# A recurrence's block transpose that writes SBUF, and a tanh that reads it there

## The chip, the core and the metric

The kernel runs on one core of a Trainium2 chip. The metric is device time in microseconds, from one launch to its end, as the median of several executions. All inputs and the output are float32 in the device's memory; the kernel is written out engine by engine, with its own semaphores.

## What is computed

The input `x` is 2 x 1024 x 256, with a condition `cond` of 2 x 256. Two blocks follow each other, each with a residual. The first is a hyperbolic transformer block (modulated norm, attention with 16 heads of 16 over 1,024 positions, a feed-forward part of 1,024, Möbius additions). The second is a recurrence over the 1,024 positions, with the condition as its first state:

```python
x = x + _L0_cond_ref(x, cond_1024[:, None, :], ...)      # the transformer block
x = x + _L1_cond_ref(x, cond_1024, L1_cond_Wx, L1_cond_Wh, L1_cond_b)

# inside _L1_cond_ref(x, h0, Wx, Wh, b):
xW = jnp.einsum('ntd,dh->nth', x, Wx) + b
def step(prev_h, xw_t):
    next_h = jnp.tanh(xw_t + prev_h @ Wh)
    return (next_h, next_h)
_, hs = jax.lax.scan(step, h0, jnp.swapaxes(xW, 0, 1))
```

Each step of the recurrence needs the state of the step before, a row of 256 for each of the two sequences.

## The kernel before, in words

The positions are cut into 16 tiles (TILES) of 64 positions (TOK) for both sequences, which fills 128 partitions. A first stage, up to about 281 us, makes queries, keys and values of all tiles (`project`, `prepare` on each engine). The rest is one walk over time slots: `walk` calls `slot(n, t)` on every engine for tile n and position t. A slot holds one step of the recurrence (`rnn_step`), and behind it in each engine's queue a piece of the attention of tile n+2 (`att`) and of the output and feed-forward part of tile n+1 (`post`), as `plan` and the constants above it (lines 88 to 100) set them out. The order on each engine is fixed when the kernel is built, and an engine's queue runs strictly in that order.

A step of the recurrence goes round three engines:

- TensorE (PE), lines 1206 to 1217: 16 matmuls (2 halves of the state by 4 column groups) add the state times `wh` into a PSUM bank `z`, columns 0 to 63. The bank already holds the bias, copied in by VectorE (line 1024, the "bias copy"), and the input's part (`inputs`, L1203). The weights loaded are 16 columns of `hist`, the states of a block of 8 steps (BLK), so a bank serves 8 steps and the two banks of `z_bank` take turns.
- VectorE (DVE), lines 1003 to 1006: when the matmuls of the step are done (semaphore `z_pe_step`), a transpose by blocks of 32 x 32 turns columns 0 to 63 of the bank, so that the state runs down the partitions. It writes columns 64 to 127 of the same bank, and signals `tr_v`.
- ScalarE (ACT), lines 708 to 715: when the transpose is done, the tanh of 4 elements a partition (2 halves x 2 sequences) goes from the bank to the next place of `hist` in SBUF, and signals `h_a`, on which the next step's matmuls wait.

Behind the tanh in ACT's queue stand the exponentials of the attention (L632), mostly one a slot; behind the transpose in DVE's queue stand the vector work of `post` and the copies of `att`; behind the recurrence's matmuls on PE stand the attention's matmuls (L1129, L1142), those of the output and feed-forward part (L1175, L1191), and in some slots a matmul that only keeps PE at work (`keep_clock`, L1075).

The step on DVE and on ACT:

```python
v.transpose(z[:, 64:128], z[:, 0:64]).then_inc(s["tr_v"], 1)                          # L1006

act.wait_ge(s["tr_v"], n * TOK + t + 1)                                               # L712
a.activation(hist[:, :, ROWS * (t + 1):ROWS * (t + 1) + B],
             z[:, 64:128].rearrange("p (c r) -> p c r", c=2)[:, :, B * m:B * m + B],
             ACT.Tanh).then_inc(s["h_a"], 1)
```

Of the kernel before, what the change touches and what calls it, by code (L numbers as in the profile page):

```python
# [25 lines left out]
P = 128  # L26
B, S, D = 2, 1024, 256
# [8 lines left out]
BLK = 8  # L36
# [141 lines left out]
def build(nc, x, cond, w_q, b_q, w_k, b_k, w_v, b_v, w_o, b_o, w_f1, b_f1, w_f2, b_f2, w_ada, b_ada,  # L178
          w_x, w_h, b_h, out):
    with ExitStack() as ctx:  # L180
        def sb(name, shape, dt=F32):
            return ctx.enter_context(nc.sbuf_tensor(name, shape, dt))

        def sem(name):
            return ctx.enter_context(nc.semaphore(name))
# [26 lines left out]
        halves = sb("halves", [P, 2, TILES])  # L212
        hist = sb("hist", [P, 2, (TOK + 1) * ROWS])
        xT = sb("xT", [P, DC, P])
        scal = sb("scal", [P, 40, TILES])
        alpha_all = sb("alpha_all", [P, TILES])
        beta_all = sb("beta_all", [P, TILES])
# [41 lines left out]
        z_bank = bank[0:2]  # L259
# [14 lines left out]
        s = {n: sem(n) for n in names}  # L274
# [256 lines left out]
        def _(act):  # L531
# [175 lines left out]

            def rnn_step(n, t):
                m = t % BLK
                z = z_bank[(t // BLK) % 2]  # L710

                act.wait_ge(s["tr_v"], n * TOK + t + 1)  # L712
                a.activation(hist[:, :, ROWS * (t + 1):ROWS * (t + 1) + B],  # L713
                             z[:, 64:128].rearrange("p (c r) -> p c r", c=2)[:, :, B * m:B * m + B],
                             ACT.Tanh).then_inc(s["h_a"], 1)

            def slot(n, t):
                if isinstance(n, int) and (n, t) == (-1, TOK - 1):
                    act.wait_ge(s["h0_in"], 16 * 2 * QUAD)
                    act.nop().then_inc(s["h_a"], 1)  # L720
                if live(n):
                    rnn_step(n, t)
                parts(n, t, att, post)
# [6 lines left out]
        def _(dve):  # L730
            v = nc.vector
# [271 lines left out]
            def rnn_step(n, t):  # L1003
                z = z_bank[(t // BLK) % 2]
                dve.wait_ge(s["z_pe_step"], n * TOK + t + 1)
                v.transpose(z[:, 64:128], z[:, 0:64]).then_inc(s["tr_v"], 1)  # L1006

            def store(n, hh):

# [16 lines left out]
            def slot(n, t):  # L1026
                if live(n):
                    rnn_step(n, t)
                if live(n) and t % BLK == BIAS and t // BLK + 1 < TOK // BLK:
                    bias(n, t // BLK + 1)  # L1030
                if live(n + 1) and t == FIRST_INPUTS - 1:
                    bias(n + 1, 0)
                if live(n):
                    if t == FLUSH[0] + 3:
                        store(n, 0)
                if t == FLUSH[1] + 3 and (not isinstance(n, int) or 1 <= n <= TILES):
                    store(n - 1, 1)
                parts(n, t, att, post)
                if t == TOK - 1:
                    restart()  # L1040
# [261 lines left out]
```

## Time and profile before

| | us |
|---|---|
| median of 3 runs | 1380.99 |
| lowest, highest | 1378.32, 1384.71 |
| the profiled execution, device time | 1383.51 |
| its span (first to last instruction) | 1381.7 |
| first stage, up to the first transpose of the recurrence | 281.2 |
| from the first to the last transpose (281.2 to 1376.8) | 1095.6 |

In the rows below, PE is TensorE's matmul part and PEld its weight loads, DVE is VectorE, ACT ScalarE, POOL GpSimd. A row names the line of the kernel, the operation, what it writes and reads by the program's names ("bank" is a PSUM bank, the other names lie in SBUF), and the shape, as partitions x elements. The ends of matmuls are modelled; their starts are recorded. Two instructions of DVE or of ACT that follow each other without a wait overlap in the records, so an instruction right behind another reads a little shorter than one that starts on an idle engine.

### The profile page before, as it was taken

What the parts mean: (1) busy time and instruction counts of PE and PEld (TensorE: products, weight loads), DVE (VectorE), ACT (ScalarE), POOL (GpSimd) and SP (SyncE); (2) the same over time, 40 slices, a digit from 0 to 9 for tenths busy, and PEclk for the clock granted to TensorE, in tenths of its full rate; (3) what the DMA queues carried; (4) which work ended last, traced back from release to release, by engine and by line L of the source; (5) the groups of instructions that cost most, each with busy time, mean ns of one, the idle gap of its engine ahead of it and who ended that gap; (6) DMA issues with size and microseconds to landing.
All of it is one profiled execution on the core that took longest, in us unless ns stands there. A gap on an engine that the chain in (4) does not pass through costs nothing.

```text
span 1381.7 us, 73700 instructions
## 1 busy us (share of the span) xinstructions
PE 1225.7 (89%) x33491; PEld 830.0 (60%) x33491; DVE 636.8 (46%) x2405; ACT 657.2 (48%) x2178; POOL 392.4 (28%) x1345
## 2 busy tenths in 40 slices
PE   2788598899999999999999999999999999988887
PEld 0444366666666666666666666666666666654533
DVE  3599802244444444444444444444444444444332
ACT  0355466455555454545454545454545454522211
POOL 2645302332323232323232323231323232323200
PEclk9899889799999999999999999999999999999999
DMA  9000000000000000000000000000000000000000
GB/s 248 1 1 0 1 7 3 2 11 6 14 6 14 6 13 8 12 9 11 9 10 9 11 9 10 9 10 10 10 10 10 10 10 9 9 9 9 5 8 6
DMA packets 15883, 19.57 MB, mean 14 GB/s; under 512 B 3537, under 2 KB 14929, under 8 KB 15570
## 3 DMA queue, kind: packets, MB, share of 16 engines
q1 hardware_dynamic: 13680, 12.07, 3.1%
q8 instruction: 262, 4.29, 1.3%
q10 hardware_dynamic: 1890, 2.79, 0.8%
q14 instruction: 51, 0.42, 0.1%
HBM read 10.66 MB, written 2.10 MB: 9 GB/s over the span
## 4 chain that ended last, share of the span: by engine, by line
PE 56%; DVE 22%; ACT 11%; issue 6%; POOL 4%; DMA 1%; SPq 0%; DVEq 0%; ACTq 0%
PE bank L1214 22%; DVE bank L1006 6%; PE bank L1175 6%; PE bank L1142 6%; PE bank L1129 5%; PE bank L1191 5%; PE bank L1075 4%; ACT hist L713 4%; ACT xp_buf L632 4%; PE bank L1063 3%; POOL scal L377 2%; PE bank L1163 1%; DMA xp_buf<-in_x_dram 1%; DVE work L1015 1%; DVE nw L822 1%
## 5 line engine op out<-in xcount | busy, mean ns | idle before, releaser
L1006 DVE STREAM_TRANSPOSE bank<-bank 128x64 f32<-128x64 f32 x1024 | 271.3, 265 | 588.2 <-PE bank L1214 583.7
L1214 PE MATMUL bank<-wh,hist 128*16 128x64 f32 x16384 | 428.8, 222 | 66.5 <-ACT hist L713 46.1
L713 ACT ACTIVATE hist<-bank 128x4 f32<-128x4 f32 x1024 | 178.3, 174 | 562.1 <-DVE bank L1006 553.6
L1214 PEld LDWEIGHTS bank<-wh,hist 128*16 128x16 f32 x16384 | 249.3, 96 | 250.5 <-ACT hist L713 209.1
L632 ACT ACTIVATE xp_buf<-bank 128x512 f32<-128x512 f32 x512 | 302.2, 594 | 15.5 <-PE bank L1129 13.7
L1142 PE MATMUL bank<-xp_buf,vals 128*17 128x64 f32 x8192 | 232.9, 223 | 0.4 <-ACT xp_buf L632 0.4
L1129 PE MATMUL bank<-qT,kT 96*128 96x64 bf16 x4096 | 210.1, 195 | 16.3 <-ACT xp_buf L632 7.8
L1129 PEld LDWEIGHTS bank<-qT,kT 96*128 96x128 bf16 x4096 | 157.1, 99 | 61.2 <-ACT xp_buf L632 33.9
L1075 PE MATMUL bank<-ident_bf 128*128 128x128 bf16 (+3 forms) x705 | 177.7, 306 | 2.5 <-DVE mod L785 2.5
L1142 PEld LDWEIGHTS bank<-xp_buf,vals 128*17 128x17 f32 x8192 | 138.2, 98 | 27.0 <-issue 3.5
L377 POOL TENSOR_TENSOR scal<-scal,halves 128x1 f32<-128x1 f32 (+1 forms) x210 | 122.1, 582 | 51.4 <-ACT work L696 18.6
L410 POOL TENSOR_TENSOR scal<-scal,tiny 128x1 f32<-128x1 f32 x80 | 15.2, 190 | 395.8 <-DVE scal L924 139.6
L1075 PEld LDWEIGHTS bank<-ident_bf 128*128 128x128 bf16 x705 | 60.9, 99 | 67.8 <-issue 9.7
L1175 PE MATMUL bank<-wf,work 128*128 128x128 f32 x512 | 92.4, 305 | 3.3 <-ACT work L675 3.3
L1191 PE MATMUL bank<-wf,work 128*128 128x256 f32 x256 | 85.3, 416 | 0.0
L1175 PEld LDWEIGHTS bank<-wf,work 128*128 128x128 f32 x512 | 69.0, 196 | 17.2 <-ACT work L675 5.7
L1203 PE MATMUL bank<-wx,xT 128*16 128x64 f32 x2048 | 77.0, 220 | 0.2
L1063 PE MATMUL bank<-ident,work 128*128 128x128 f32 x320 | 65.4, 290 | 1.7 <-DVE work L926 0.5
L510 POOL TENSOR_TENSOR scal<-scal 128x1 f32<-128x1 f32 x16 | 3.1, 193 | 179.3 <-ACT work L683 179.3
L1069 PE MATMUL bank<-ident_bf,stackb 128*96 128x128 bf16 x384 | 30.9, 230 | 25.8 <-DVE stackb L855 24.1
L1089 PE MATMUL bank<-work 128*128 128x512 f32 (+1 forms) x128 | 45.0, 506 | 4.2 <-ACT work L567 4.2
L1203 PEld LDWEIGHTS bank<-wx,xT 128*16 128x16 f32 x2048 | 43.5, 97 | 2.8 <-issue 1.3
(195 smaller groups left out, 1193.8 us busy)
## 6 DMA issues: line engine op xcount, KB each, us to landing
xp_buf<-in_x_dram SPq DMA_DIRECT2D x4, 512.0 KB, 14.0
wf<-in_L_cond_w_f_dram SPq DMA_DIRECT2D x2, 1024.0 KB, 12.9
work<-in_x_dram SPq DMA_DIRECT2D x32, 64.0 KB, 2.2
work<-work SPq DMA_DIRECT2D x16, 128.0 KB, 2.0
out_dram<-work SPq DMA_DIRECT2D x64, 32.0 KB, 2.1
qf<-in_L_cond_w_ada_dram ACTq DMA_DIRECT2D x2, 768.0 KB
bf<-in_L_cond_b_f_dram ACTq DMA_DIRECT2D x1, 512.0 KB, 12.7
work<-in_L_cond_w_q_dram SPq DMA_DIRECT2D x1, 256.0 KB, 16.4
```

What stands on the lines that cost most here:

```text
L377: link(g.tensor_tensor(dst, src, halves[:, half, 0:n], ALU.pow))
L632: a.activation(probs[:, gb % 2, j, :], s_bank[u % 2][:, :], ACT.Exp).then_inc(s["p_a"], 1)
L713: a.activation(hist[:, :, ROWS * (t + 1):ROWS * (t + 1) + B], z[:, 64:128].rearrange("p (c r) -> p c r", c=2)[:, :, B * m:B * m + B], ACT. ...
L1006: v.transpose(z[:, 64:128], z[:, 0:64]).then_inc(s["tr_v"], 1)
L1063: mm = t_.transpose(dst[:, c * P:(c + 1) * P], src[:, c * P:(c + 1) * P], ident[:])
L1075: return t_.matmul(bk[:, P * first:P * last].rearrange("p (a n) -> p a n", a=n), ident_bf[:], ident_bf[:].rearrange("p (a n) -> p a n", a= ...
L1129: mm = t_.matmul(s_bank[u % 2][:, kc * TOK:(kc + 1) * TOK], kT[:, h, b, kc * P:(kc + 1) * P], qT[:, h, b * TOK:(b + 1) * TOK], start=(kc = ...
L1142: mm = t_.matmul(o_bank[32 * j:32 * j + HD + 1, w * TOK:(w + 1) * TOK], vals[:, kc, b, QUAD * g + j, :], probs[:, w % 2, j, kc * TOK:(kc + ...
L1175: mm = t_.matmul(bk[:, o:o + P], aT[:, c, :], wf1[:, c, n * P:(n + 1) * P], start=(c == 0), stop=(c == DC - 1))
L1191: mm = t_.matmul(m_bank[:, 256:512], y1T[:, c, :], wf2[:, c, :], start=(c == 0), stop=(c == FC - 1))
L1203: t_.matmul(dst, xT[:, part, ROWS * k:ROWS * (k + 1)], wx[:, part, cols], start=False, stop=False, skip_group_check=True)
L1214: mm = t_.matmul(z[32 * j:32 * j + ROWS, 0:64], hist[:, c, base:base + ROWS], wh[:, c, 64 * j:64 * j + 64], start=False, stop=(c == 1 and ...
```

## The change

A small buffer `zT` in SBUF (128 partitions x 64 elements) is added. The block transpose of each step writes `zT` instead of columns 64 to 127 of its own bank, and the tanh reads its four elements from `zT`. Nothing else is changed: the number and order of the instructions on each engine and all semaphores are as before. There is one `zT` for all steps; a transpose waits for matmuls that wait for the tanh which read it last. From the added line on, the lines of the changed file have numbers that are higher by one, up to the tanh's step, where a line fewer makes them the same again.

```diff
@@ -212,6 +212,7 @@
         hist = sb("hist", [P, 2, (TOK + 1) * ROWS])
         xT = sb("xT", [P, DC, P])
+        zT = sb("zT", [P, 2, 32])
         scal = sb("scal", [P, 40, TILES])
@@ -707,11 +708,10 @@
             def rnn_step(n, t):
                 m = t % BLK
-                z = z_bank[(t // BLK) % 2]
 
                 act.wait_ge(s["tr_v"], n * TOK + t + 1)
                 a.activation(hist[:, :, ROWS * (t + 1):ROWS * (t + 1) + B],
-                             z[:, 64:128].rearrange("p (c r) -> p c r", c=2)[:, :, B * m:B * m + B],
+                             zT[:, :, B * m:B * m + B],
                              ACT.Tanh).then_inc(s["h_a"], 1)
@@ -1003,7 +1003,7 @@
             def rnn_step(n, t):
                 z = z_bank[(t // BLK) % 2]
                 dve.wait_ge(s["z_pe_step"], n * TOK + t + 1)
-                v.transpose(z[:, 64:128], z[:, 0:64]).then_inc(s["tr_v"], 1)
+                v.transpose(zT[:].rearrange("p c r -> p (c r)"), z[:, 0:64]).then_inc(s["tr_v"], 1)
```

## Rows read from the trace of the kernel before

**Rows 1.** The page, part 1: busy us (share of the span) xinstructions.

```profile
PE 1225.7 (89%) x33491; PEld 830.0 (60%) x33491; DVE 636.8 (46%) x2405; ACT 657.2 (48%) x2178; POOL 392.4 (28%) x1345
```

**Rows 2.** Waits: engine line <- waited for: us in total, times, longest.

```profile
DVE bank L1006 <- PE bank L1214: 583.7, 864, 1.3
ACT hist L713 <- DVE bank L1006: 553.6, 905, 1.4
PEld bank L1214 <- ACT hist L713: 209.1, 596, 1.0
...
PE bank L1214 <- ACT hist L713: 46.1, 159, 0.8
```

**Rows 3.** Chain of waits, one turn of the recurrence: start us, us, what.

```profile
704.49 0.28 DVE bank L1006
704.76 0.02 issue
704.79 0.18 ACT hist L713
704.97 0.04 issue
705.01 0.46 PE bank L1214 x16
...
705.50 0.28 DVE bank L1006
```

**Rows 4.** Windows, both stages: window and length; each engine's busy; PEclk, DMA share, GB/s.

```profile
0.00:281.00 281.00, 205.37 (x2498) 130.69 (x2498) 148.24 (x409) 129.26 (x249) 100.57 (x223) 0.90 0.12 33
281.00:1381.70 1100.70, 1020.37 (x31005) 699.27 (x30993) 488.61 (x1996) 527.94 (x1929) 291.85 (x1123) 1.00 0.03 9
```

**Rows 5.** Timeline, PE late: start us, us, engine line, out<-in xcount [idle before <-releaser].

```profile
741.96 0.70 PE L1191 MATMUL bank<-wf,work 128*128 128x256 f32 x2
...
742.28 0.17 ACT L713 ACTIVATE hist<-bank 128x4 f32<-128x4 f32 x1 [0.40 <-DVE bank L1006]
...
742.59 0.42 PE L1214 MATMUL bank<-wh,hist 128*16 128x64 f32 x16
```

**Rows 6.** Single lines, ACT: ns min/median/max, first to last start us, shape.

```profile
L713 ACT ACTIVATE hist<-bank x1024: 152/174/193, 281.5 to 1377.1; 128x4 f32<-128x4 f32 x171
...
L567 ACT ACTIVATE work<-bank x16: 361/374/384, 46.5 to 148.2; 128x256 f32<-128x256 f32 x16
...
L692 ACT ACTIVATE work<-work x16: 417/417/417, 265.3 to 1294.5; 128x256 f32<-128x256 f32 x16
...
L688 ACT ACTIVATE work<-bank x32: 573/592/597, 257.9 to 1288.6; 128x512 f32<-128x512 f32 x32
...
L679 ACT ACTIVATE work<-work x16: 622/622/631, 256.5 to 1281.3; 128x512 f32<-128x512 f32 x16
...
L661 ACT ACTIVATE scal<-scal x16: 194/195/202, 231.5 to 1254.0; 128x1 f32<-128x1 f32 x16
```

**Rows 7.** Chain of waits, where L983 on DVE releases L692 on ACT.

```profile
744.78 0.02 issue
744.81 0.42 ACT work L692
```

**Rows 8.** Single lines, DVE, with the columns of rows 6.

```profile
L1006 DVE STREAM_TRANSPOSE bank<-bank x1024: 256/265/266, 281.2 to 1376.8; 128x64 f32<-128x64 f32 x171
...
L926 DVE TENSOR_TENSOR work<-bank,fac x16: 399/400/416, 222.8 to 1242.1; 128x256 f32<-128x256 f32 x16
...
L972 DVE TENSOR_TENSOR work<-work,mod x16: 399/400/424, 247.6 to 1272.2; 128x256 f32<-128x256 f32 x16
...
L912 DVE TENSOR_TENSOR nw<-nw x48: 174/174/178, 220.3 to 1240.3; 128x16 f32<-128x16 f32 x48
...
L1024 DVE COPY bank<-bh x128: 186/189/228, 278.3 to 1362.3; 128x64 f32<-128x64 f32 x128
```

**Rows 9.** The page, part 4: shares of the chain that ended last, by line.

```profile
PE bank L1214 22%; DVE bank L1006 6%; PE bank L1175 6%; PE bank L1142 6%; PE bank L1129 5%; PE bank L1191 5%; PE bank L1075 4%; ACT hist L713 4%; ACT xp_buf L632 4%; PE bank L1063 3%; POOL scal L377 2%; PE bank L1163 1%; DMA xp_buf<-in_x_dram 1%; DVE work L1015 1%; DVE nw L822 1%
```

## The prediction

> **What bounds the kernel now.** I read the page first: PE is busy 89% of the span, DVE 46%, ACT 48% [rows 1]. That looks like a TensorE-bound kernel, but busy shares don't say what a step waits for. The second view is the list of waits [rows 2]: the two longest by far are DVE's transpose waiting for the recurrence's matmuls (583.7 us, 864 times) and ACT's tanh waiting for the transpose (553.6 us, 905 times), and PE waits for the tanh on top (209.1 and 46.1 us). These are one loop: matmuls, transpose, tanh, matmuls, 1,024 times in series, from 281.2 us to 1377.1 us. Third, one turn of that loop in the chain of waits [rows 3]: transpose at 704.49, tanh at 704.79, matmuls at 705.01, next transpose at 705.50. That is 1.01 us a turn, made of transpose 0.28, tanh 0.18, matmuls 0.46, and 0.02 to 0.04 between them. The clock is not the matter: the granted clock over the recurrence is 1.00 (the higher level, 2.4 GHz) against 0.90 in the stage before [rows 4].
>
> The number on which all rests is how many of the steps go at the pace of this loop. In each of the 1,023 steps after the first I took the start of the first recurrence matmul less the end of the tanh before it. In 684 steps it is 53 to 56 ns, nearly always 53 or 54: PE was ready and started the moment the tanh's signal arrived; the turn of [rows 3] is such a step. In 27 more it is up to 100 ns, in 211 it lies between 100 and 150 ns, in 101 above that: there PE is still at other work when the tanh is done, as behind the feed-forward matmuls of L1191 [rows 5], where the tanh of 742.28 ends at 742.45 and the matmuls start at 742.59, and a step takes 1.09 us. So 684 steps pay for every nanosecond added to the loop, 27 for a part of it, and 312 have 47 ns or more of slack that swallows it. The mean step agrees: (1376.8 - 281.2) / 1023 = 1.071 us, a mixture of 1.01 and longer.
>
> **The change part by part.** It moves no instruction and adds none; per step the same transpose and the same tanh run in the same place of their queues, with the same semaphores. Two things change: where the transpose writes, and where the tanh reads. The waits stay as they are, and one buffer is enough, since the next transpose waits for matmuls which wait for the tanh that reads it. So nothing new is queued behind anything.
>
> The tanh reads SBUF. It takes 174 ns now, from a bank [rows 6]. The price of the source shows in ACT's other instructions with SBUF as output. At 256 elements, with the engine idle before them (as it is before 997 of the 1,024 tanhs): 384 ns from a bank (the longest of L567; the ones with an idle engine before them are those), 417 ns from SBUF (L692, all 16 alike) [rows 6]. That is +33 ns. At 512 elements, right behind other work: 592 from a bank, 622 from SBUF [rows 6], +30 ns. The difference doesn't grow with the size, so it is a fixed price of the read. The smallest case agrees: a tanh of one element from SBUF takes 195 ns right behind other work [rows 6]; three elements more are 2.5 ns ((622 - 417) / 256 = 0.8 ns each), so 198, or +24 ns as the lower end. I take +33, the one that is measured on an idle engine. The signal's way is not touched: from DVE's end to ACT's start it is 32 to 34 ns for the tanh, which reads a bank, and the same for L653 and L692, which read SBUF (0.02 in the chain, ahead of the tanh of [rows 3] as ahead of L692 [rows 7]).
>
> The transpose writes SBUF. It takes 265 ns now [rows 8]. No row shows a transpose into SBUF, so this is bounded from both sides. First the source is no matter for DVE: a tensor-tensor of 256 elements into SBUF has a median of 400 ns from a bank (L926) and from SBUF (L972) [rows 8]. A small one in SBUF (16 elements, L912) takes 174 ns, and 16 cycles at the slope of about 1.04 ns an element are 17, so 157 ns are fixed. (The slope: L972 takes 424 when it is not right behind other work, and (424 - 174) / 240 = 1.04.) The only plain DVE instruction that writes a bank in the recurrence is the bias copy of 64 elements, at most 228 ns [rows 8], which is what it takes on an idle engine. At one element a slot that is 228 - 67 = 161 fixed, as good as the 157 of SBUF: the destination costs nothing. At two elements a slot it would be 228 - 33 = 195: a write to a bank would cost 34 to 38 ns more than one to SBUF. The transpose itself has 265 - 67 = 198 fixed. If it must take in a block of 32 columns before it can give out the first (a transpose by blocks can hardly do otherwise), 33 ns of this belong to the operation, and 8 ns are left. The first reading leaves almost nothing over and is the nearer one; I take -5 ns for the transpose, with 0 and -41 (198 down to 157) as the ends. On the other side, the copy right behind other work takes 189, 122 fixed, where L972 in the same place takes 400, some 133 fixed: a bank could be 11 ns the cheaper destination, so +11 is the end above.
>
> The sum: +33 - 5 = +28 ns a turn. 684 steps x 28 ns = 19.2 us, the 27 steps with little slack add under 0.5 us, and in the 312 others the slack covers it: 19 us. The profiled execution took 1383.5 us with a span of 1381.7; it would become 1402.5. It stood 2.5 us above the median of the three runs, so against that median of 1381.0 the forecast is 1400.
>
> The Trainium skill, "VectorE: DVE Perf Modes", section "The TRN2 errata", gives ScalarE 224 cycles from SBUF against 172 from PSUM at 1.2 GHz, which is an estimated 43 ns against the 33 of the row; with it the sum would be 684 x 38 ns = 26 us. The row decides.
>
> **The rivals.** (a) The write to SBUF pays the tanh back in part or in full. For it speaks the second reading of the bias copy, and that the transpose reads and writes one bank at once, which no other instruction here does; against it, that the 33 ns of the block's filling are then unexplained. At a transpose of 245 ns, midway between 265 and 265 - 41, it is net +13 ns, 9 us: 1390. At 231 ns (the 34 of the second reading), net -1: 1380, no change.
>
> The Trainium skill's same page, section "Specifications", says that VectorE sits closer to SBUF and ScalarE closer to PSUM; its table in "The three transpose paths" has 311 ns for a 128x128 bf16 block transpose into SBUF, from which an estimated 245 ns for 64 elements would follow; that is the middle of this rival, 1390 again. No row here shows a transpose into SBUF.
>
> (b) Faster than before. The mechanism is a transpose slowed by its own bank: reads and writes of one bank in the same slots. All that it could owe to this is the 198 ns of fixed cost less the 157 ns of a plain instruction, -41. It decides from a transpose below 232 ns on. Net -8 ns on 684 steps is 5.5 us: 1375.5. To be faster by more than 0.5% (6.9 us) it needs 10 ns net, a transpose cheaper than any plain instruction of its size; and PE, whose own work is close behind in many steps, would give less than the full sum. Hence a small chance.
>
> (c) Fewer steps pay. The chain that ended last gives L1006 6% and L713 4% of the span [rows 9], which is 83 us / 0.27 or about 300 transposes. In steps such as that at 707.03 it runs through PE's other work, since PE shows no idle time before the matmuls. If only these 300 steps paid, the sum would be 300 x 28 ns = 8.4 us: 1389.5. Against it: the end of a matmul is modelled, and a start always 53 to 54 ns behind the tanh can't come from PE's own queue.
>
> **How the numbers follow.** Forecast (net 20 to 35 ns, 1394 to 1405): 0.62. Dearer, up to net +44 (1411): 0.05. In between, by (a) in part or by (c), 1387 to 1394: 0.15. No net change, by (a) in full: 0.12. Faster by (b): 0.06. What a measurement of this kernel tells from no change is about 0.5%, 6.9 us, so 1374 to 1388 is "the same". Slower 0.78; same 0.17; faster 0.05. The range leaves out (b) and the dearest end: 1380 to 1408.
>
> **What would show it.** The tanh's mean at 205 to 208 ns (174 now); the transpose's at 258 to 265; the loop's pace in undisturbed steps at 1.035 to 1.045 us; the recurrence longer by 17 to 22 us and the 281 us ahead of it as before; the granted clock still 1.00; steps such as that of [rows 5] still at 1.09 us. Wrong it would be if the transpose falls to 245 ns or less, if the tanh stays below 195, or if the pace rises by the full 28 ns and the recurrence by less than 12 us: then fewer steps pay than I counted.

## The result, and the profile after

| | before | changed |
|---|---|---|
| median of 20 runs each, us | 1381.6 | 1389.1 |
| ratio | | 1.0054, 95% interval 1.0039 to 1.0069 |
| span of the profiled execution, us | 1381.7 | 1384.9 |
| first to last transpose, us | 1095.6 | 1102.4 |

The change costs 7.5 us. Nearly all of it lies in the recurrence, which is 6.8 us longer in the two profiled executions; the stage ahead of it was 3.7 us shorter in the changed one (first transpose at 277.5 instead of 281.2 us). The change doesn't touch that stage, and over all kernels run here the first transpose lies anywhere between 274.5 and 283.1 us, so I compare recurrences by their own length.

Both changed instructions, by their single lines (ns min/median/max, first to last start, shape), against [rows 6] and [rows 8]:

```profile
L713 ACT ACTIVATE hist<-zT x1024: 188/206/209, 277.8 to 1380.2; 128x4 f32<-128x4 f32 x171
...
L1006 DVE STREAM_TRANSPOSE zT<-bank x1024: 241/250/252, 277.5 to 1379.9; 128x64 f32<-128x64 f32 x171
```

The tanh went from 174 to 206 ns, the transpose from 265 to 250. One turn in the chain of waits of the changed kernel (start us, us, what), against [rows 3]:

```profile
704.42 0.26 DVE zT L1006
704.69 0.02 issue
704.71 0.21 ACT hist L713
704.92 0.04 issue
704.97 0.46 PE bank L1214 x16
...
705.45 0.26 DVE zT L1006
```

In this turn nothing but the two durations differs: the signals still take 0.02 and 0.04, the matmuls 0.46. The turn is 1.03 us instead of 1.01; step by step the usual turn went from 1011 to 1027 ns. The list of waits (us in total, times, longest) against [rows 2], and the windows (busy of PE, PEld, DVE, ACT, POOL; granted clock; DMA) against [rows 4]:

```profile
DVE zT L1006 <- PE bank L1214: 606.2, 892, 1.6
ACT hist L713 <- DVE zT L1006: 532.5, 898, 1.6
PEld bank L1214 <- ACT hist L713: 222.9, 659, 1.0
```

```profile
277.00:1384.90 1107.90, 1023.52 (x31011) 699.13 (x31009) 476.55 (x1996) 557.57 (x1929) 293.99 (x1124) 1.00 0.03 9
```

The weight loads wait 13.8 us longer in all for the tanh (222.9 against 209.1); the clock granted over the recurrence is 1.00 as before.

Now the point on which the prediction turned. Each step of the loop, from one transpose's start to the next one's, can be set against the same step of the kernel before, since the order of work is the same in every tile. The 64 slots of a tile fall into four kinds. The table has the change of a slot's median over ten whole tiles (2 to 11), summed over the slots of its kind; it was worked out from the starts and ends of all transposes, tanhs and recurrence matmuls. By "side chain" I mean a row of small operations on GpSimd whose result an instruction in DVE's or ACT's queue waits for, while the loop's transpose or tanh stands behind it in the same queue. A negative number is a slot that got shorter.

| kind of slot | slots | change, ns a tile |
|---|---|---|
| pure: the turn is the loop and nothing else | 32 | +530 |
| late by DVE's own work behind the transpose (8, 14, 52, 56, 57; slot 20 is counted here too, see below) | 6 | -81 |
| late by a wait for a side chain through GpSimd (6, 26, 48) | 3 | -71 |
| PE late: its own work is not done when the tanh is | 23 | -4 |
| sum | 64 | +374 |

Sixteen tiles of 0.374 us are 6.0 us, most of the 6.8. The pure slots pay 16.6 ns each, as the durations say. The late slots of PE pay nothing, as forecast. The nine slots in between give back 152 ns a tile.

Slot 20 is in the wrong row. Its transpose does start 71 ns later behind the matmuls than in a pure slot, but DVE has long been idle by then (0.38 us in the last line; start us, us):

```profile
646.54 0.16 DVE L767 RECIPROCAL scal<-scal 128x1 f32<-128x1 f32 x1
647.09 0.27 DVE L1006 STREAM_TRANSPOSE bank<-bank 128x64 f32<-128x64 f32 x1 [0.38 <-PE bank L1214]
```

It pays like a pure slot and adds +17 ns to the row's -81; what the 71 ns are stays open.

### The profile page after: what moved, and what is told of

Read it like the earlier page. It is cut to its first block, busy times and chain, and to the rows that moved or that the text cites. A ratio compares the mean times of both kernels' runs of the same rounds, so it can differ in the third digit from the quotient of the medians.

```text
span 1384.9 us, 73700 instructions
## 1 busy us (share of the span) xinstructions
PE 1221.8 (88%) x33491; PEld 825.9 (60%) x33491; DVE 624.8 (45%) x2405; ACT 687.0 (50%) x2178; POOL 394.3 (28%) x1345
## 4 chain that ended last, share of the span: by engine, by line
PE 53%; DVE 22%; ACT 13%; issue 6%; POOL 5%; DMA 1%; SPq 0%; DVEq 0%; ACTq 0%; POOLq 0%
PE bank L1214 22%; DVE zT L1006 6%; PE bank L1175 6%; PE bank L1142 6%; PE bank L1191 5%; ACT hist L713 5%; PE bank L1129 5%; ACT xp_buf L633 4%; PE bank L1075 3%; PE bank L1063 2%; POOL scal L378 2%; DMA xp_buf<-in_x_dram 1%; PE bank L1163 1%; DVE nw L822 1%; DVE work L1015 1%
## 5 line engine op out<-in xcount | busy, mean ns | idle before, releaser
L1006 DVE STREAM_TRANSPOSE zT<-bank 128x64 f32<-128x64 f32 x1024 | 255.8, 250 | 607.9 <-PE bank L1214 606.2
L713 ACT ACTIVATE hist<-zT 128x4 f32<-128x4 f32 x1024 | 211.3, 206 | 540.1 <-DVE zT L1006 532.5
L1214 PEld LDWEIGHTS bank<-wh,hist 128*16 128x16 f32 x16384 | 248.8, 96 | 259.3 <-ACT hist L713 222.9
L633 ACT ACTIVATE xp_buf<-bank 128x512 f32<-128x512 f32 x512 | 296.2, 582 | 12.4 <-PE bank L1129 10.6
```

Of the source, the lines that this page charges most:

```text
L633: a.activation(probs[:, gb % 2, j, :], s_bank[u % 2][:, :], ACT.Exp).then_inc(s["p_a"], 1)
L1006: v.transpose(zT[:].rearrange("p c r -> p (c r)"), z[:, 0:64]).then_inc(s["tr_v"], 1)
L1214: mm = t_.matmul(z[32 * j:32 * j + ROWS, 0:64], hist[:, c, base:base + ROWS], wh[:, c, 64 * j:64 * j + 64], start=False, stop=(c == 1 and ...
```

## The experiments

### The price of source and place by itself

Behind the last slot of the kernel before, thirteen DVE instructions of 64 elements and four tanhs were run eight times, each on an idle engine:

```diff
+            z0, z1 = z_bank
+            p0, p1, p2, p3 = (probe[:, k, :] for k in range(4))
+            for _ in range(8):
+                link(v.transpose(z1[:, 64:128], z1[:, 0:64]))     # L1072, own bank
+                link(v.transpose(z0[:, 64:128], z1[:, 0:64]))     # L1073, another bank
+                link(v.transpose(p1, z1[:, 0:64]))                # L1074, bank to SBUF
+                link(v.transpose(p2, p0))                         # L1075, SBUF to SBUF
+                link(v.transpose(z0[:, 64:128], p0))              # L1076, SBUF to bank
+                link(v.tensor_copy(z1[:, 64:128], z1[:, 0:64]))   # L1077, own bank; L1078 to L1081, copies likewise
...
```

> The kernel before, with thirteen small DVE instructions of 64 elements and four ACT tanhs added behind its last slot, eight times each, every one on an idle engine. Measures the disputed cost by itself. Theory P (place: a write to SBUF is cheaper than one to any bank): the transpose out of a bank takes 265 ns into its own bank and 265 into another bank, 250 into SBUF; plain copies and adds show the same 15 ns. Theory O (own bank: reading and writing one bank is what costs): 265 into its own bank, 250 into another bank and 250 into SBUF. The source should not matter to DVE under either (transpose from SBUF into SBUF 250). A copy that takes 33 ns more into a bank than into SBUF, with source in SBUF, means one element at a time there and two in SBUF, not a dear destination. Tanh of 4 elements: 174 from a bank, 206 from SBUF; of 64 elements, 224 and 256.

Single lines of this kernel (ns min/median/max):

```profile
L1072 DVE STREAM_TRANSPOSE bank<-bank x8: 265/265/266, 1377.9 to 1402.7; 128x64 f32<-128x64 f32 x8
...
L1073 DVE STREAM_TRANSPOSE bank<-bank x8: 265/266/266, 1378.2 to 1403.0; 128x64 f32<-128x64 f32 x8
...
L1074 DVE STREAM_TRANSPOSE probe<-bank x8: 249/250/251, 1378.5 to 1403.3; 128x64 f32<-128x64 f32 x8
...
L1075 DVE STREAM_TRANSPOSE probe<-probe x8: 245/245/246, 1378.8 to 1403.6; 128x64 f32<-128x64 f32 x8
...
L1077 DVE COPY bank<-bank x8: 232/233/233, 1379.4 to 1404.1; 128x64 f32<-128x64 f32 x8
...
L1079 DVE COPY probe<-bank x8: 223/224/224, 1379.9 to 1404.7; 128x64 f32<-128x64 f32 x8
...
L1080 DVE COPY probe<-probe x8: 195/195/196, 1380.2 to 1404.9; 128x64 f32<-128x64 f32 x8
...
L1081 DVE COPY bank<-probe x8: 227/228/228, 1380.4 to 1405.2; 128x64 f32<-128x64 f32 x8
...
L1082 DVE TENSOR_TENSOR bank<-bank,probe x8: 231/232/233, 1380.7 to 1405.4; 128x64 f32<-128x64 f32 x8
...
L1084 DVE TENSOR_TENSOR probe<-bank,probe x8: 223/224/225, 1381.2 to 1406.0; 128x64 f32<-128x64 f32 x8
...
L739 ACT ACTIVATE probe<-bank x8: 175/175/175, 1406.4 to 1413.3; 128x4 f32<-128x4 f32 x8
...
L742 ACT ACTIVATE probe<-probe x8: 206/206/206, 1406.6 to 1413.6; 128x4 f32<-128x4 f32 x8
```

The own bank is not the matter: 265 and 266 ns into the own and into another bank. What counts is that the place is SBUF: 250. So theory O falls and P stands, though not to its letter: the plain addition gains 8 ns, not 15 (232 to 224), the plain copy out of a bank 9 (233 to 224), and the transpose from SBUF into SBUF takes 245 ns, not 250. The copy from SBUF takes 33 ns more into a bank than into SBUF (228 against 195). By itself this would fit both readings of the bias copy in the prediction: 64 elements at one every 1.04 ns against half that, or a bank that is dear by 33 ns. But a bank that is dear by 33 ns would show it for the copy out of a bank and for the addition too, and they lose 9 and 8. So the first reading is the right one for the rate, and a small price of the bank is left beside it. The tanh's source costs 31 ns at 4 elements. The Trainium skill, "VectorE: DVE Perf Modes", section "Specifications", has VectorE closer to SBUF and ScalarE closer to PSUM; both signs agree with these rows (VectorE 250 into SBUF against 265 into a bank, ScalarE 206 from SBUF against 175 from a bank).

### Each half of the change alone

The tanh reads SBUF, the transpose stays in its bank. The buffer read is never written by the transpose, so this kernel doesn't compute the recurrence's values; the order and the shapes of all instructions of the loop are those of the changed kernel:

```diff
             def rnn_step(n, t):
...
                 a.activation(hist[:, :, ROWS * (t + 1):ROWS * (t + 1) + B],
-                             z[:, 64:128].rearrange("p (c r) -> p c r", c=2)[:, :, B * m:B * m + B],
+                             zT[:, :, B * m:B * m + B],
```

> Half of the change: the tanh reads a buffer in SBUF that is filled once with 0.25, the transpose still writes its own bank, so the recurrence's values are not computed. The loop gains 32 ns a turn, twice what the full change added (about 16.5). Theory A (nearly every step whose matmuls start right behind the tanh pays, and the slots where the transpose was already held in DVE's queue by a chain through GpSimd give some back): +13 to +17 us on the time. Rival B (only the 300 steps of the chain pay): +9.6 us. Rival C (all 684 steps pay in full, nothing is given back): +22 us. The held transposes (slots 6, 8, 14, 26, 48, 56 of a tile) should start less late than now.

Measured: 1399.3 us, ratio 1.0121, 95% interval 1.0098 to 1.0144, that is +17 us (13.5 to 19.9); the recurrence grew by 15.6 us. That is theory A's size; B (+9.6) is out and C (+22) lies above the interval. Of the slots that A names as held, 6, 26 and 48 were less late; 8, 14 and 56 were not.

The transpose writes SBUF, the tanh reads the bank, which nothing fills any more, so again the recurrence's values are not computed:

```diff
-                v.transpose(z[:, 64:128], z[:, 0:64]).then_inc(s["tr_v"], 1)
+                v.transpose(zT[:].rearrange("p c r -> p (c r)"), z[:, 0:64]).then_inc(s["tr_v"], 1)
```

> The other half: the transpose writes the SBUF buffer, the tanh still reads columns 64 to 127 of the bank, which hold what was there at the start, so the recurrence's values are not computed. The loop loses 15 ns a turn. Theory A: the pure turns go from 1011 to 996 ns and the time falls by 5 to 7 us (ratio 0.995 to 0.996), with the held transposes later by as much as the loop ran ahead. Rival B (300 steps): -4.5 us. Rival D (TensorE's own work is right behind in most steps and takes the gain): under -3 us, with the turns staying above 1003 ns.

Measured: 1372.9 us, ratio 0.9943, 95% interval 0.9920 to 0.9966, by the ratio -7.9 us (-11.1 to -4.7); the recurrence shrank by 7.5 us, and the usual turn went to 996 ns. D falls: PE's own work did not take the gain. B (-4.5) lies just outside the interval; the table below, where all 32 pure slots move, is the better evidence against it. The two halves add up but for 1.3 us: +15.6 - 7.5 = +8.1 us against 6.8 for both. By kind of slot, in ns a tile:

| kind | both | tanh alone | transpose alone |
|---|---|---|---|
| pure (32) | +530 | +1017 | -462 |
| DVE's own work (6) | -81 | +42 | -155 |
| side chain (3) | -71 | -130 | +113 |
| PE late (23) | -4 | +3 | +1 |
| sum | +374 | +932 | -503 |

Taken together the side-chain slots move against the loop: a slower loop finds the chain further on, a faster one waits longer for it. (It is so in each column for slots 6 and 26; slot 48 has +4, -14 and +4.) Slots 8, 14, 56 and 57 don't care for the tanh's 32 ns, and all but 57 get shorter with the transpose; the +42 are slot 20 (+32), which pays as a pure slot does, and slot 52, which becomes a pure one (+15).

### The side chain cut short

In both kernels the power operations of GpSimd in the recurrence's stage (0.58 us each) were replaced by products of constants:

```diff
+                if short[0]:
+                    link(g.tensor_tensor(dst, halves[:, half, 0:n], halves[:, half, 0:n], ALU.mult))
+                else:
+                    link(g.tensor_tensor(dst, src, halves[:, half, 0:n], ALU.pow))
```

> The kernel before, with the power operations of the recurrence's stage on GpSimd (0.58 us each) replaced by products of constants (about 0.19 us), so the side chain through GpSimd is some 0.4 us shorter per power and the norms and Moebius factors are wrong. Theory A (the transposes of slots 6, 14, 26, 48 and 56 of each tile are late because DVE's queue stands still for that chain): those delays go or shrink to what DVE's own work takes, 14 and 26 to nothing, -5 to -9 us in all. Rival (they are late for DVE's own work alone): under -1 us.

Measured: 1374.6 us, ratio 0.9927, 95% interval 0.9898 to 0.9955, which is 6 to 14 us less. The recurrence was 4.4 us shorter: over the whole trace the three side-chain slots lost 7.1 us, and the pure ones grew by 2.7, in single steps that differ from one trace to the next. Slot 6 of one tile on DVE, first in the kernel before, then with the short chain (start us, us):

```profile
700.03 0.27 DVE L1006 STREAM_TRANSPOSE bank<-bank 128x64 f32<-128x64 f32 x1 [0.75 <-PE bank L1214]
700.41 0.48 DVE L942 SCALAR_TENSOR_TENSOR work<-work,scal,mod 128x256 f32<-128x256 f32 x1
700.93 0.42 DVE L946 CUSTOM_DVE_ANT_0 work<-work 128x256 f32<-128x256 f32 x1
701.28 0.08 DVE L946 DVE_READ_ACCUMULATOR2_ANT scal<- 128x1 f32 x1
701.28 0.26 DVE L1006 STREAM_TRANSPOSE bank<-bank 128x64 f32<-128x64 f32 x1
```

```profile
694.13 0.27 DVE L1013 STREAM_TRANSPOSE bank<-bank 128x64 f32<-128x64 f32 x1 [0.74 <-PE bank L1221]
694.30 0.44 DVE L949 SCALAR_TENSOR_TENSOR work<-work,scal,mod 128x256 f32<-128x256 f32 x1
694.78 0.42 DVE L953 CUSTOM_DVE_ANT_0 work<-work 128x256 f32<-128x256 f32 x1
...
695.14 0.27 DVE L1013 STREAM_TRANSPOSE bank<-bank 128x64 f32<-128x64 f32 x1
```

Before, the gate's multiplication starts 0.11 us behind the end of the transpose, because it waits for a factor from GpSimd, and the next transpose comes 1.25 us after the last. With the factor there in time the same work fits into a turn of 1.01. Slots 6, 26 and 48 lost 242, 83 and 191 ns. Slots 14 and 56, which theory A had named too, didn't move (-2 and +1 ns): those are late for DVE's own work.

> The changed kernel with the same shortened chain (norms and Moebius factors wrong in the same way). Theory A: with the chain gone the slots can no longer give anything back, so this stands +9 to +11 us above the kernel before with the short chain (16.5 ns x some 600 steps), against 7 us between the two as they were; in the trace the late transposes change by the transpose's -15 ns or less. Rival (what was given back had another reason): the difference stays at 7 us.

Measured: 1381.7 us, 7.1 us above the kernel before with the short chain; the recurrence 6.9 us longer. In whole the expected 9 to 11 us did not come, and the sum stays where it was, which is what the rival says. By kind, though, the three former side-chain slots now pay (+68 ns a tile instead of -71), and the sum of the medians is some +480 ns a tile instead of +374, 1.7 us more over 16 tiles. What hides that in the whole are, in part, steps in which the 16 matmuls of the recurrence came out stretched: 19 in the trace of the kernel before with the short chain, 8 in that of the changed one. By the starts of the matmuls they cost some 3.9 and 2.4 us. So the side chain's giving back is shown by slot, and is worth 1.5 to 2 us; the interval of the time can't show it.

### Why slot 14 got shorter by 63 ns

It holds -63 of the -81 ns of its kind, more than a transpose that is 15 ns shorter can give. DVE's timeline in this slot, in the kernel before and in the changed one:

```profile
708.53 0.27 DVE L1006 STREAM_TRANSPOSE bank<-bank 128x64 f32<-128x64 f32 x1 [0.75 <-PE bank L1214]
708.83 0.35 DVE L950 TENSOR_SCALAR work<-work,scal 128x256 f32<-128x256 f32 x1
709.22 0.48 DVE L952 SCALAR_TENSOR_TENSOR work<-work,scal 128x256 f32<-128x256 f32 x1
709.62 0.26 DVE L1006 STREAM_TRANSPOSE bank<-bank 128x64 f32<-128x64 f32 x1
```

```profile
708.53 0.25 DVE L1006 STREAM_TRANSPOSE zT<-bank 128x64 f32<-128x64 f32 x1 [0.78 <-PE bank L1214]
708.71 0.31 DVE L950 TENSOR_SCALAR work<-work,scal 128x256 f32<-128x256 f32 x1
709.05 0.48 DVE L952 SCALAR_TENSOR_TENSOR work<-work,scal 128x256 f32<-128x256 f32 x1
709.56 0.25 DVE L1006 STREAM_TRANSPOSE zT<-bank 128x64 f32<-128x64 f32 x1
```

L950 waits for nothing in either. In the changed kernel it starts 75 to 79 ns ahead of the transpose's end in all 15 tiles that have such a slot. In the kernel before it starts 31 or 32 ns behind that end in 14 of them. The Trainium skill, "VectorE: DVE Perf Modes", section "Two Vector instructions with no wait between them", gives a rule that fits: an instruction is held until all before it have ended when its output starts at another quarter of the partitions than the last write into the same memory, or an input at another than the last read from the same memory. The last write into SBUF ahead of slot 14 is the output addition (L1015) in slot 8, at partition 96, as long as the transposes write banks. The trace of the kernel before already has a tile without it: the first, whose slot 8 has no output of an earlier tile to add. There L950 starts 91 ns ahead of the end, though the transpose writes its bank:

```profile
295.98 0.27 DVE L1006 STREAM_TRANSPOSE bank<-bank 128x64 f32<-128x64 f32 x1 [0.75 <-PE bank L1214]
296.15 0.31 DVE L950 TENSOR_SCALAR work<-work,scal 128x256 f32<-128x256 f32 x1
```

The half with the transpose alone agrees (slot 14 lost 94 ns), and so does the half with the tanh alone (-2). The rule was tested further by a one-element copy at partition 0, in both kernels:

```diff
             def slot(n, t):
...
+                if live(n) and t in (10, 54):
+                    v.tensor_copy(spot[:], tiny[:])
                 parts(n, t, att, post)
```

> The kernel before plus a copy of one element from SBUF to SBUF on DVE in slots 10 and 54 of each tile. It answers why slot 14 fell from 1091 to 1027 ns with the change: before, L950 starts 31 ns behind the end of the transpose, after, 78 ns ahead of it. Theory H: an instruction is held until the one before has ended when the last write into SBUF began at another group of 32 partitions than its own; here that was the output addition L1015 (partition 64 or 96), and only the transpose into SBUF (partition 0) changed that, as the one-element copy does too. Then L950 overlaps here as well, slot 14 goes to about 1011, L995 in slot 56 overlaps too and that slot loses some 110 ns: 0.15 to 0.2 us a tile, -2 to -3 us. Rival: what freed L950 was that the instruction ahead of it wrote SBUF rather than a bank; then nothing changes here (within 0.5 us by the trace).

DVE's timeline in slot 14 of the kernel before with that copy:

```profile
707.37 0.27 DVE L1007 STREAM_TRANSPOSE bank<-bank 128x64 f32<-128x64 f32 x1 [0.75 <-PE bank L1217]
707.54 0.31 DVE L951 TENSOR_SCALAR work<-work,scal 128x256 f32<-128x256 f32 x1
707.89 0.48 DVE L953 SCALAR_TENSOR_TENSOR work<-work,scal 128x256 f32<-128x256 f32 x1
708.37 0.27 DVE L1007 STREAM_TRANSPOSE bank<-bank 128x64 f32<-128x64 f32 x1
```

The transpose still writes a bank, and L950 (here L951) overlaps it. Slot 14 went from 1091 to 1010 ns and slot 56 from 1221 to 1125; slot 26, on the side chain, took back 22. Both slots went as the rule has it, and the rival falls. A copy at partition 96, which by the rule would change nothing, was not run. Time: 1380.0 us, ratio 0.9989, 95% interval 0.9971 to 1.0007; the recurrence was 2.5 us shorter by the trace, no difference by the time.

> The changed kernel plus the same two copies. Theory H: slot 14 stays at 1027, since L950 overlaps already; L995 (held still, as its input follows a read at partition 64) overlaps now and slot 56 loses some 110 ns, about -1.5 us against the changed kernel, so +0.3 to +0.5% against the kernel before. Rival: no change in either slot.

Slot 14 stayed at 1027 and slot 56 went from 1205 to 1078 ns, as the rule has it. The recurrence was 3.1 us shorter by the trace than the changed kernel's; the time doesn't show it: 1387.7 us, ratio 1.0060 to the kernel before, 95% interval 1.0036 to 1.0084.

### Attempts at a faster kernel

The output additions hold the next transpose in slot 8. They were spread over two slots:

```diff
-                    if t == FLUSH[0] + 3:
-                        store(n, 0)
+                    if t in (FLUSH[0] + 3, FLUSH[0] + 4):
+                        store(n, 0, t - FLUSH[0] - 3)
...
-                if t == FLUSH[1] + 3 and (not isinstance(n, int) or 1 <= n <= TILES):
-                    store(n - 1, 1)
+                if t in (FLUSH[1] + 3, FLUSH[1] + 4) and (not isinstance(n, int) or 1 <= n <= TILES):
+                    store(n - 1, 1, t - FLUSH[1] - 3)
```

> The kernel before, its output addition on DVE (two of 0.42 us in slot 8 and two in slot 52, which hold the next transpose by 177 and 17 ns) spread over two slots each. Theory A (the side chain through GpSimd from slot 6 to slot 14 sets when slot 14 ends): slot 8 gains 177 ns and slot 14 is later by about as much, so under 1 us is left of the 2.8 us. Rival (delays in different slots simply add): -2.8 us.

1383.5 us, ratio 1.0009, 95% interval 0.9989 to 1.0029. Slots 8 and 52 gained their 176 and 17 ns, but slot 14 didn't move (-1): theory A named the wrong place, and most of the gain was lost elsewhere. Slot 26 took back 25, slot 53 15 and slot 11 46 ns. The 46 of slot 11 are a mixture of tiles in which the matmuls came out stretched (19 steps against 9), whose cause stays open. The recurrence was 0.2 us longer. By this neither theory A nor its rival (-2.8 us) came out.

Besides, the side chain behind the first Möbius addition was moved one slot later:

```diff
-GATE, MOB_TANH, X1, LOG_GUESS, LOG_TANH, LOG_FIX, NORM, T2 = 18, 21, 26, 30, 31, 32, 37, 38
+GATE, MOB_TANH, X1, LOG_GUESS, LOG_TANH, LOG_FIX, NORM, T2 = 18, 21, 27, 31, 32, 33, 38, 39
...
-FIRST_INPUTS = 61
+FIRST_INPUTS = 62
```

> The kernel before with that spread and, besides, everything of the side chain behind the first Moebius addition one slot later (from X1 at slot 15 to the xT copy at 61, and the inputs of the next tile at 62 and 63), which gives the chain a slot of slack ahead of slot 14. Theory A: slots 8 and 14 gain 177 and 80 ns and slot 26 up to 110, so 0.2 to 0.36 us a tile, -3 to -5.5 us. Rival (the delay reappears further on, at 26 or 62, where the chain must have ended): within 1 us of the kernel before, or slower if the inputs at slot 62 come late.

1394.3 us, ratio 1.0071, 95% interval 1.0046 to 1.0097, slower. The chain's slots fell by 294 ns a tile, but the feed-forward work came to lie on other neighbours: slots 14, 21, 46 and 49 grew by 290, 284, 376 and 448 ns. Moving this part of the order by one slot costs more than the slack it gives.

At last the spread additions with the one-element copies behind them:

```diff
             def slot(n, t):
...
+                if live(n) and t in (11, 55):
+                    v.tensor_copy(spot[:], tiny[:])
```

> The kernel before with the output additions spread over two slots each and the one-element copies behind them (slots 11 and 55). With both, slots 8, 14 and 56 should lose 177, 80 and 110 ns, -4 to -5.5 us if nothing is given back; if the side chain or the code of other engines takes it back, -1 to -3 us.

By slot it did what was hoped (8: -177, 14: -79, 56: -122), and the recurrence was 4.3 us shorter in the trace. The time shows nothing of it: 1380.3 us, ratio 1.0003, 95% interval 0.9982 to 1.0023. It is no better than the kernel before.

## Where the prediction was right and where it was wrong

- **What bounds the kernel**: right. The loop of matmuls, transpose and tanh sets the pace; the halves alone moved the time by +17 and -8 us though neither touches PE.
- **The tanh, +33 ns**: right (+32; 31 in the measurement by itself). The price of a source could be read from other ACT instructions on an idle engine.
- **The transpose, -5 ns**: wrong in size, -15. The step that failed is the choice of the end by the bias copy: its first reading (one element at a time into a bank) was right, but from it I took the place to be free for every instruction. It is 8 ns on an addition and 15 on a transpose. This took the 28 ns a turn to 18, and to 17 with the tanh's 32; 684 steps x 17 ns are 11.6 us instead of 19.2.
- **684 steps pay**: wrong. They do start their matmuls 53 ns behind the tanh (53 to 58, not to 56 as I wrote), but I had looked for slack only ahead of the matmuls, not ahead of the transpose. In 132 of the 684 the transpose (or the tanh) itself was late, nearly always behind other work in its queue (slot 20 excepted). 552 pure steps paid 9.4 us in the trace; the 132 gave back 2.2 us instead of paying 2.2, and the steps with PE late 0.4: 6.8 us.
- **"So nothing new is queued behind anything", no instruction moves**: true of the order, but the place of a write changed when the instruction behind it may start (slot 14, -63 ns a tile, some 0.9 us in all).
- **Rivals**: (a), the write to SBUF pays part of the tanh back, is what happened, at 15 ns. That the time (1389.1) falls on its 1390 is luck: it had a transpose of 245 ns and 684 paying steps; with the 250 ns measured those steps would make 12 us, 1393, and it was the steps that didn't pay which brought that down. (b), the own bank, is out: another bank takes the same 266 ns. (c), fewer steps pay, holds in part: not the chain's 300, but 552. The time landed in the stated range, which had been drawn wide enough to take in these rivals; the forecast itself was 19 us, and 7.5 were measured.
- **The signs**: the tanh at 206 ns, the clock at 1.00 and the PE-late slots came as said. The transpose at 250 ns (258 to 265 said), the usual turn at 1.027 us (1.035 to 1.045) and the recurrence longer by 6.8 us (17 to 22) did not.

## What to carry to other kernels

In a loop that goes round several engines, count the steps that pay by the wait ahead of each instruction of the loop, not of one: a step whose transpose is already late behind other work pays nothing for what is upstream of that wait, and one late for a side chain can even give back. Price a moved operand on both sides, the one who reads it and the one who writes it: here SBUF for a PSUM bank cost ACT 31 ns and gave DVE 15, so this small buffer between them is better left in PSUM. And compare kernels slot by slot where the order of work repeats; it shows changes of 20 ns that the time can't.

## What was not expected of the hardware

- A DVE instruction's start, with no wait of its own, depends on the last write into SBUF, by all that the traces show on the partition at which it began: L950 started 31 ns behind the transpose's end behind an addition into partitions from 96 on, and 75 to 91 ns ahead of it behind a write at partition 0, a difference of 80 ns in the slot; a one-element copy placed four slots ahead is enough.
- A transpose of 128x64 takes 265 ns into a bank and 250 into SBUF, whichever bank; from SBUF it is 5 ns quicker (260 and 245).
